# The expert weights' loads issued from SyncE's queue instead of ScalarE's, and the zero fills 24 activations later

## The edit

The six loads of the experts' weights are issued by SyncE, right behind the load of the second group's x, instead of by ScalarE behind the retention's constants. The fills, which were placed after the 3rd, 6th, ... activation step of ScalarE's list, are each placed 24 steps later. The order of the steps, the data and the semaphores stay as they were.

```diff
@@ -515,7 +515,7 @@
         FILLS = 16 * len(fills) // COPIES
         fill_at = {}
         for n in range(len(fills)):
-            fill_at[3 * n + 2 if n < len(fills) // COPIES else 12 * n - 9 * (len(fills) // COPIES) + 2] = n
+            fill_at[3 * n + 26 if n < len(fills) // COPIES else 12 * n - 9 * (len(fills) // COPIES) + 26] = n
         MEMSETS = 4
 
 
@@ -578,6 +578,9 @@
                 if (line, step) == ("a1", "x"):
                     if i >= 1:
                         load_x(i)
+                    if i == 1:
+                        for dst, src in expert_loads:
+                            sp.dma_start(dst, src).then_inc(experts_in, 16)
                 else:
                     steps[line, step](i)
             sp.wait_ge(out_done, 16 * GROUPS)
@@ -1051,8 +1054,6 @@
 
             for dst, src in a_loads:
                 act.dma_start(dst, src).then_inc(a_consts_in, 16)
-            for dst, src in expert_loads:
-                act.dma_start(dst, src).then_inc(experts_in, 16)
             act.preload_act_table_set(LOG_EXP)
             act.wait_ge(gru_consts_in, GRU_CONSTS)
             act.wait_ge(setup_dve, MEMSETS)
@@ -1061,7 +1062,7 @@
                 steps[line](step, i)
                 if n in fill_at:
                     i, lo, hi = fills[fill_at[n]]
-                    if n == 2:
+                    if n == 26:
                         act.wait_ge(setup_pool, 1)
                     act.dma_start(xs[i].rearrange("(p r) d -> p (r d)", p=128)[:, lo:hi], flat(yg)[:, 0:hi - lo])\
                         .then_inc(zeroed[i], 16)
```

## The computation

```python
h = _L0_tok_ref(x, Wf, bf, Wi, bi, Wh, bh)     # zf, zi, zh = x @ W + b; log-space scan over time; exp
h = h + _L0_attn_ref(_layernorm(h), ...)       # retention, silu gate, wo, norm, gelu feed-forward, norm
h = h + _L0_ffn_ref(_layernorm(h), ...)        # shared experts + routed experts, at most C tokens each
...
expert_in = jnp.zeros((E, C + 1, D), x.dtype).at[se, safe_slot].set(x_flat[st])
hg = jnp.einsum('ecd,efd->ecf', expert_in, w_gate)
hu = jnp.einsum('ecd,efd->ecf', expert_in, w_up)
expert_out = jnp.einsum('ecf,edf->ecd', jax.nn.silu(hg) * hu, w_down)
```

## The kernel as it stood

| | |
|---|---|
| median of three runs | 2742.46 us (2738.46 to 2745.18) |
| the profiled execution's own time | 2745.75 us |
| its span in the trace | 2743.9 us |
| busy: TensorE, VectorE, ScalarE, GpSimd | 80%, 71%, 70%, 63% |
| chain that ended last: TensorE, ScalarE, VectorE, issue, ScalarE's queue | 34%, 24%, 22%, 11%, 2% |
| mean granted TensorE clock | 0.872 of full speed |

### Its profile

One profiled execution on the slowest core, in us unless ns is written; L12 is line 12 of the kernel. 1 busy time (PEld: TensorE's weight loads), 2 busy tenths in 40 slices (PEclk: granted clock), 3 DMA queues, 4 the chain that ended last, 5 costly groups with the idle time before them and its releaser, 6 DMA issues.

```text
span 2743.9 us, 41119 instructions
## 1 busy us (share of the span) xinstructions
PE 2201.3 (80%) x11863; PEld 1581.7 (58%) x11863; DVE 1960.4 (71%) x5578; ACT 1918.7 (70%) x3457; POOL 1736.9 (63%) x1541
## 2 busy tenths in 40 slices
PE   2678778899999998899888789887998898888600
PEld 0444445666666666666666567664666676766500
DVE  1578887687887998788886776887877966555422
ACT  2567567877988887787877686876878766766400
POOL 0016455054447777777777676777677667777776
PEclk6778789998999999999998899888999988999855
DMA  7323233233333443444343344432334333555411
GB/s 213 141 93 118 103 111 114 77 107 89 102 97 98 137 115 109 120 135 123 109 125 99 98 137 119 113 85 67 102 106 117 98 109 104 157 155 160 130 29 29
DMA packets 425369, 305.34 MB, mean 111 GB/s; under 512 B 55274, under 2 KB 404114, under 8 KB 421060
## 3 DMA queue, kind: packets, MB, share of 16 engines
q1 hardware_dynamic: 342868, 193.71, 23.8%
q0 software_dynamic: 73728, 65.37, 9.5%
q10 hardware_dynamic: 8560, 43.64, 4.5%
HBM read 154.46 MB, written 181.93 MB: 123 GB/s over the span
## 4 chain that ended last, share of the span: by engine, by line
PE 34%; ACT 24%; DVE 22%; issue 11%; POOL 7%; ACTq 2%; DMA 0%; POOLq 0%; DVEq 0%
POOL yg L1099 7%; PE PS L804 6%; PE PS L816 5%; PE PS L731 5%; PE PS L606 3%; ACT hT L1044 2%; ACT ff L958 2%; PE PS L810 2%; ACT s_t L1037 2%; PE PS L599 2%; ACT xT L1029 2%; PE PS L602 1%; PE PS L789 1%; ACT ff L961 1%; DVE yg L1464 1%
## 5 line engine op out<-in xcount | busy, mean ns | idle before, releaser
L1082 POOL DMA_INDIRECT xs<-xtok,rows x768 | 836.4, 1089 | 744.9 <-DVE rows L1398 431.4
L1099 POOL DMA_INDIRECT yg<-ys,rows x768 | 898.3, 1170 | 253.7 <-issue 240.0
L816 PE MATMUL PS<-wdn,hT 64*128 x2432 | 362.1, 291 | 111.0 <-ACT hT L1044 109.8
L816 PEld LDWEIGHTS PS<-wdn,hT 64*128 64x128 f32 x2432 | 306.0, 194 | 224.9 <-issue 221.2
L804 PE MATMUL PS<-wgu,xT 128*128 x2432 | 373.8, 301 | 50.2 <-ACT xT L1029 46.7
L804 PEld LDWEIGHTS PS<-wgu,xT 128*128 128x128 f32 x2432 | 323.4, 206 | 116.2 <-issue 103.1
L1050 ACT ACTIVATE yo<-PS 128x512 f32<-128x512 f32 x304 | 180.0, 592 | 86.3 <-PE PS L816 83.5
L810 PE MATMUL PS<-eye,p_t 128*64 128x128 f32 x1216 | 194.2, 285 | 40.0 <-DVE p_t L1455 39.0
L1044 ACT ACTIVATE hT<-PS 64x512 f32<-64x512 f32 x304 | 176.9, 582 | 39.8 <-PE PS L810 37.3
L1448 DVE TENSOR_SCALAR s_t<-s_t 128x256 f32<-128x256 f32 x304 | 98.0, 323 | 145.6 <-ACT s_t L1034 144.7
L810 PEld LDWEIGHTS PS<-eye,p_t 128*64 128x64 f32 x1216 | 133.6, 116 | 109.6 <-DVE p_t L1455 74.1
(11 more groups left out here) (257 smaller groups left out, 4781.6 us busy)
## 6 DMA issues: line engine op xcount, KB each, us to landing
xa<-xs SPq DMA_DIRECT2D x304, 256.0 KB
ys<-yo SPq DMA_DIRECT2D x304, 256.0 KB
xs<-yg ACTq DMA_DIRECT2D x30, 1152.0 KB, 4.5
xs<-xtok,rows POOLq DMA_INDIRECT x768
yg<-ys,rows POOLq DMA_INDIRECT x768
hs<-h SPq DMA_DIRECT2D x32, 252.0 KB
hr<-hs SPq DMA_DIRECT2D x32, 252.0 KB
out<-hr SPq DMA_DIRECT2D x32, 252.0 KB
```

The source lines that it names most:

```text
L816: last = mm(M[:, t], hT[:, t], wdn[:, bass.ds(e, 128)], start=True, stop=True)
L1082: pool.indirect_dma_start(xs[s % COPIES][0:ROWS[s], :], bass.IndirectOffsetOnAxis(ap=rows[:, b % HELD, i:i + 1].bitcast(u32), axis=0), xto ...
L1099: pool.indirect_dma_start(yg[0:T, n % YB, j * D:(j + 1) * D], None, ys[s % COPIES][0:ROWS[s], :], bass.IndirectOffsetOnAxis(ap=rows[:, b % ...
```

## On the chip

Faster: a run takes 1.1% less time than it did.

The change made the kernel faster: 2707.65 us (median of four runs, 2706.34 to 2715.81) against 2740.46 us before (four runs), a ratio of 0.9886 with a 95% interval of 0.986 to 0.9912. Of 2740.46 us that is 31.2 us, between 24.1 and 38.4.

The account below looks back on a forecast made before the run. At the start the kernel was taken as bound by ScalarE's instruction stream, held by 27.2 us of load issues. The whole head start was expected at the end: 2742.5 - 28.1 = 2714.4 us; predicted 2715, range 2706 to 2724.

Parts of the forecast that it names:

- The head start: At the kernel's start: ScalarE's fourth activation (L886) can start near 15.4 us instead of 43.47, 28.1 us earlier.
- it reaches the end whole: From ScalarE's fourth activation to the kernel's end: engine order is kept, so all 28.1 us arrive, giving 2714.4 us.
- SyncE's issues stay off the path: SyncE's stream, about 15 to 43 us: takes 27 us of issues; third group's x needed only some 60 us after first's.
- the fills stay ahead of the first scatter: Before the first scatter, expected at 166 us: fills start 24 activations later, with some 40 us to spare.
- the strongest way to another outcome: Late fills crowd memory, first scatter stays near its old time: 2742 to 2753 us; within 0.3% 0.06, slower 0.02.

## Looking back

### Why the prediction was right, and where an estimate was off

**The cause.** ScalarE issued the six loads of the experts' weights ahead of its first activation, and was held by them until 38.25 us, while TensorE's first products lay finished at 14.7. Moved to SyncE, the loads let ScalarE's fourth activation start at 15.30 us instead of 43.47, and the kernel ended 31.2 us sooner by the ratio of 0.9886 (24.1 to 38.4). That the start of ScalarE is what counts was shown from both sides. With the loads moved alone, the fills left early, the kernel took 0.9898 of its time before (27.9 us of 2735.85). With the whole change in place but ScalarE made to wait until the weights had landed, at 48.82 us, it took 1.0004. With the fills moved alone it took 0.9989, with 1 inside the interval.

**A better clock as the cause: not in the profiled pair.** The mean granted clock of TensorE rose from 0.872 to 0.875 in the profiled executions, but the kernel before has more time at its start in which TensorE stands idle at 0.50 (20 to 40 us, for one). From ScalarE's fourth activation to its last one, the kernel before took 2548.4 us and the kernel after 2547.5, both at a mean clock of 0.90. All but 0.9 us of the difference between these two executions, up to that last activation, lies ahead of the fourth activation. Of the other executions of these two kernels there is no trace.

**The head start, predicted as 28.1 us: right.** The prediction let ScalarE wait for the last of the first group's products, to about 14.7 us, and put its fourth activation near 15.4 instead of 43.47. It started at 15.30, which is 28.17 us earlier.

**That it reaches the end whole: right, as far as the runs can tell.** The prediction took 28.1 us as the gain at the end, and the measured interval, 24.1 to 38.4, holds it. The order of the instructions is fixed on every engine and waits only on semaphores, so a late first link delays everything behind it even though ScalarE is busy only 70% of the span. But the lead was not constant in the two profiled executions. Matched activation by activation it was 28.2 us in the first group, 33.9 after some 310 us of the kernel before, 27.5 at 1410, 36.0 at 1850 and 29.1 at ScalarE's last activation; the spans differ by 29.9. The granted clock of TensorE goes with the largest of such steps. One is the same stretch of work in the kernel before (first row) and after (second row), in which the lead grows from 30.4 to 33.9 us; a row has each engine's busy us (instructions) in the order TensorE, its weight loads, VectorE, ScalarE, GpSimd, then the granted clock, the DMA share and GB/s:

```profile
232.00:308.00 76.00, 59.34 (x197) 32.91 (x196) 59.08 (x176) 44.31 (x68) 37.96 (x34) 0.77 0.29 100
```

```profile
201.60:274.10 72.50, 55.27 (x197) 31.53 (x196) 59.14 (x176) 44.08 (x68) 37.03 (x33) 0.83 0.30 104
```

197 matmul, 176 VectorE and 68 ScalarE instructions in both, VectorE and ScalarE busy for the same time, but 76.0 against 72.5 us at a clock of 0.77 against 0.83: TensorE was busy 59.34 us in one and 55.27 in the other. Steps go the other way too: from 1232 to 1254 us of the kernel before, the same 71 matmuls took 22.1 us at a clock of 0.85, and 27.5 after at 0.63, and the lead fell from 34.0 to 28.7. Not every step is the clock's: about 1400 us the lead grew by 2.5 us at 0.93 in both, and what did that is open. A late start of a few us can be hidden by them: with ScalarE held until the weights had landed, its fourth activation came 7.05 us later than in the kernel before, and the time was only 1.1 us longer (4.7 less to 6.8 more). In its trace the delay is carried to 1418 us and then lost in a stretch that took 73.0 us at a clock of 0.95, against 81.7 at 0.85. The 3 us by which the measured gain exceeds the sum lie within that scatter and within the interval; no run assigns them to the change.

**That SyncE's issues stay off the path: right, with less to spare than was said.** The prediction estimated that the third group's x, which stands behind the weights in SyncE's stream, would be needed some 60 us after the first group's. That was off: the product came at 56.76 us, 47 us after the first group's at 9.32. The memory was quiet from about 50 us, so some 7 us were left. With the loads moved and the fills left early that margin was used up: the product waited 10.4 us for x, and ScalarE lost 6.6 us of its lead. This is what the later fills are for, although the ratios of the two kernels (0.9886 and 0.9898) do not tell it from zero.

**That the fills stay ahead of the first scatter: right.** It was expected near 166 us with the fills done, and came at 163.3 (193.8 before), while the last fill that it needs was issued at 106.9; GpSimd waited for VectorE's row numbers. That late fills would keep the scatter at its old time and so eat up the gain, which was the strongest way to another outcome, did not happen.

**Issue time.** The six loads held ScalarE's stream for 27.2 us, and SyncE's for 23.4 after the change, while the DMA engines were busy 0.91 to 1.05 of the time from 10 to 40 us in both kernels. The Trainium skill, in "DMA: Bandwidth & Descriptors", section "Issuing engines are not separate DMA queues", says that transfers of all issuing engines share the same 16 DMA engines, so that another issuing engine saves only the issue time. The trace agrees: the transfers took about as long as before (from issue to landing a median of 12.7 us before and 12.2 after for the first four weight loads, 13.2 and 13.4 for the last two), and what the change saved is ScalarE's issue time. The same section of the Trainium skill adds that this time is usually small beside the transfer. Here it was not: in the kernel in which ScalarE waited for the weights, their issues ran from 15.07 to 38.3 us and they had landed by 48.82.

### What to carry to other kernels

Look at what the first compute engine of the path has in its stream ahead of its first instruction: six loads that nothing needed for some 400 us held it for 27.2 us here, and in a fixed order that delay reached the end, whole as far as the runs can tell, although the engine was busy only 70% of the span. Move such loads to a queue whose engine has nothing on the path, behind the last transfer that is needed soon, and check which transfer then stands behind them. With other bulk traffic in the memory at the same time, the transfer behind them came late here (TensorE waited 10.4 us for it), though the times do not tell that kernel from the one without the wait.

### What was not expected of the hardware

How long a DMA took to issue went with what stood ahead of it in its queue, more than with its own size: in the kernel before, the fill of 1152 KB behind the six loads took 4.93 us to issue and the next ones 0.33; in the kernel after, the 250 KB load of x took 0.37 us ahead of the loads and 5.34 behind them.

Executions of one kernel differ by as much as a small change gains. The kernel with the fills moved alone took 2716.44 us at a mean clock of 0.88 and 2746.34 at 0.87 in the same series, a spread about as large as the gain that was studied. The mean clock goes with the time only loosely: another execution of it took 2743.10 us at 0.879.
